# Graph network, filter pass: node perceptron, residual, norm and table store woven into the edge loop

## The chip, the cores and the metric

One core of one Trainium2 chip. The metric is the device time of one execution in microseconds (us).

## What is computed

Four graph layers run over 6250 nodes (128 features) and 100000 edges sorted by destination; each adds its output to x, and each begins with a layer norm and a relu. The change touches the third layer and the norm of the fourth:

```python
# third layer (L2): ssp(v) = softplus(v) - log 2
h = relu(layernorm(x))
hn = h @ W_node.T + b_node
ef = ssp(ssp(e @ W_e1.T + b_e1) @ W_e2.T + b_e2)     # e: 100000 x 128 edge features
agg = segment_sum(hn[src] * ef, dst)
x = x + (ssp(agg @ W_fc1.T + b_fc1) @ W_fc2.T + b_fc2)
# head of the fourth layer
h = relu(layernorm(x))                                # gathered by source in the fourth pass
```

## The kernel before, in words

Nodes are padded to 6656 = 13 groups of 512 (`GN`, `k.NG`), edges to 98 chunks of 1024 (`k.NC`; 8 tiles of 128). Every engine runs its own program; semaphores order them. `both_paths` takes a narrow path where the edges of each tile fall into a window of 16 nodes and those of each chunk into 128, which `setup_phase` finds out (L176 to L179); else a wide path that goes through all chunks once per window of 128 nodes.

`filter_edges` (L1626) is the third layer's edge pass. GpSimd gathers the source rows (`gather_freed`, L1067): per chunk eight indirect DMAs into one of 8 row buffers; before a chunk it waits for `rows_free`, and between its quarters for the marks `filt1_ready`, `onehot_ready`, `soft_ready` of chunks five to seven back. The first turn of eight chunks is paced by the landing of its own gathers (`gather_paced`). SyncE loads 512 KB of edge features per chunk (`load`, L1670), two chunks ahead. The other engines walk through positions i with `skewed`, each handling parts of neighbouring chunks in a fixed order:

- TensorE: `second_product(i)`, `first_product(i + 2)` into the single buffer `z1` (two banks), once `z1_free` tells that the filter of chunk i + 1 has read it; `sums(i - 1)` adds the messages into the window with one-hot columns.
- ScalarE: `first_low(i + 1)` and `second_low(i)`, each absolute value, exponential, logarithm over 1024 columns.
- VectorE: `to_messages(i - 1)` (soft, then a wait for the gathered rows, then message in two halves), `first_filter(i + 1)`, `add(i - 2)` (window into `acc`), `make(i)` (one-hot).

Behind it come two stages with barriers between them. `filter_output` (L2610) loads the weights and x, adds the bias on GpSimd, and runs the perceptron over the 13 groups: product (L2644), softplus in passes of ScalarE (L2670 to L2675), mid (L2686), product (L2651), residual (L2696), row statistics (L241). `norm_phase` (L244) forms mean, variance and their root, then per group writes relu(norm) (L349, or on VectorE L300), stores it to the table in DRAM and transposes it into `m.hT` (L362, L306). Then `mixed_sum_edges`, the fourth pass, gathers from that table (L847, L881) and loads the whole of it (L1359).

Of the kernel before, what the change touches and what calls it, by code (L numbers as in the profile page):

```python
# [7 lines left out]
P = 128  # L8
# [7 lines left out]
ROUND, GATHERED = 5, 3  # L16
IN_SETUP, IN_TABLES, IN_MAXIMA = 14, 30, 20
# [30 lines left out]
def lookup_gathers(step):  # L48

    return step * 17 // 8  # L50

# [61 lines left out]
def setup_phase(nc, k, m, early):  # L113

    T, NP, N = k.T, k.NP, k.N
    with ExitStack() as ctx:
# [16 lines left out]
        with nc.Block() as block:  # L133
# [20 lines left out]
            def _(v):  # L154
# [23 lines left out]
                ch.step(v.tensor_tensor(most[:, 0:1], most[:, 2:3], most[:, 3:4], ALU.mult))  # L178
                ch.add(v.tensor_copy(m.narrow_i[:], most[0:1, 0:1]))  # L179
# [1446 lines left out]
def filter_edges(nc, k, m, acc):  # L1626
# [3 lines left out]
    with ExitStack() as ctx:  # L1630
# [15 lines left out]
        agg = [ctx.enter_context(nc.psum_tensor(f"e2_agg{n}", [P, 512], F32)) for n in range(2)]  # L1646
        consts, start, windows = sem("consts"), sem("start"), sem("windows")
# [6 lines left out]
        def walk(eng, wide, slots, per_window=None, ring=RING):  # L1654
            if not wide:
                skewed(eng, k.NC, lambda turn, j: At(k, None, turn, j, ring), slots, ring)
            else:
                with eng.Fori(0, k.NW) as w:
                    skewed(eng, k.NC, lambda turn, j: At(k, w, turn, j), slots)
                    if per_window:  # L1660
                        per_window(w)

        with nc.Block() as block:
            @block.sync
            def _(sp):
# [8 lines left out]
                both_paths(sp, m, lambda wide: over_chunks(sp, k, wide, load))  # L1674
                sp.wait_ge(consts, 64)

# [9 lines left out]
            def _(pe):  # L1686
# [6 lines left out]
                def path(wide):  # L1693
# [32 lines left out]
                    walk(pe, wide, [(0, second_product), (2, first_product), (-1, sums)])  # L1726
# [3 lines left out]
            def _(act):  # L1730
# [20 lines left out]
                both_paths(act, m, lambda wide: walk(act, wide, [(1, first_low), (0, second_low)]))  # L1751

            @block.vector
            def _(v):
# [22 lines left out]
                def path(wide):  # L1777
# [25 lines left out]
                    def add(at):  # L1803
# [5 lines left out]
                    walk(v, wide, [(-1, to_messages), (1, first_filter), (-2, add), (0, make)],  # L1809
                         lambda w: next_window(v, m, windows, w), RING2)  # L1810
# [304 lines left out]
class Node:  # L2115
# [11 lines left out]
    def sem(self, n):  # L2127
        return new_semaphore(self.nc, self.m, self.name + n)
# [481 lines left out]
def filter_output(nc, k, m, acc):  # L2610

    NG = k.NG
    with ExitStack() as ctx:
        a = Node(nc, ctx, k, m, "o2_")
        w1, w2, b1, bias = a.sb("w1", [P, P]), a.sb("w2", [P, P]), a.sb("b1", [P, 1]), a.sb("bias", [P, P])
        low, top = [a.sb(f"low{b}", [P, GN]) for b in range(2)], [a.sb(f"top{b}", [P, GN]) for b in range(2)]
        mid = [a.sb(f"mid{b}", [P, GN]) for b in range(2)]
        z_ps, y_ps = [a.ps(f"z{b}") for b in range(2)], [a.ps(f"y{b}") for b in range(2)]
        loaded, biased, z_ready, abs_ready, exp_ready, low_ready = (
            a.sem(n) for n in ("loaded", "biased", "z_ready", "abs_ready", "exp_ready", "low_ready"))  # L2620
        top_ready, mid_ready, y_ready, y_taken, measured = (a.sem(n) for n in ("top_ready", "mid_ready", "y_ready", "y_taken", "measured"))
        x_loaded = [a.sem(f"x_loaded{n}") for n in range(len(slabs(k)))]
        with nc.Block() as block:
            @block.sync
            def _(sp):
                for t, d in ((w1, k.dram["Wf1T"]), (w2, k.dram["Wf2T"]), (b1, k.dram["b_fc1"].unsqueeze(1)), (bias, k.dram["b_fc2"].partition_broadcast(P))):
                    sp.dma_start(t[:], d).then_inc(loaded, 16)
                load_x(sp, k, m, k.dram["x_dram"], x_loaded)
                sp.wait_ge(loaded, 64)

            @block.gpsimd
            def _(pool):
                pool.wait_ge(loaded, 64)
                add_bias(pool, k, m, bias, x_loaded, biased)

            @block.tensor
            def _(pe):
                pe.wait_ge(loaded, 64)

                def first(g):  # L2640
                    if g >= 2:
                        pe.wait_ge(abs_ready, g - 1)
                        pe.wait_ge(top_ready, g - 1)
                    pe.matmul(z_ps[g % 2][:], w1[:], acc[:, g * GN:(g + 1) * GN], start=True, stop=True).then_inc(z_ready, 1)  # L2644

                def second(g):
                    if g >= 2:
                        pe.wait_ge(y_taken, g - 1)
                    pe.wait_ge(mid_ready, g + 1)
                    for b in range(G4):  # L2650
                        ins = pe.matmul(y_ps[g % 2][:, b * P:(b + 1) * P], mid[g % 2][:, b * P:(b + 1) * P], w2[:], start=True, stop=True)  # L2651
                    ins.then_inc(y_ready, 1)

                first(0)
                first(1)
                for g in range(NG):
                    if g + 2 < NG:
                        first(g + 2)
                    second(g)

            @block.scalar
            def _(act):
                act.preload_act_table_set("natural_log_exp_and_others")
                act.wait_ge(loaded, 64)
                for g in range(NG):
                    t = low[g % 2]
                    act.wait_ge(z_ready, g + 1)
                    if g >= 2:
                        act.wait_ge(mid_ready, g - 1)
                    act.activation(t[:], z_ps[g % 2][:], ACT.Abs, bias=b1[:]).then_inc(abs_ready, 1)  # L2670
                    act.activation(top[g % 2][:], z_ps[g % 2][:], ACT.Relu, bias=b1[:]).then_inc(top_ready, 1)
                    act.wait_ge(abs_ready, g + 1)
                    act.activation(t[:], t[:], ACT.Exp, scale=-1.0).then_inc(exp_ready, 1)
                    act.wait_ge(exp_ready, g + 1)
                    act.activation(t[:], t[:], ACT.Ln, bias=1.0).then_inc(low_ready, 1)  # L2675

            @block.vector
            def _(v):
                v.wait_ge(loaded, 64)

                def middle(g):
                    v.wait_ge(low_ready, g + 1)
                    v.wait_ge(top_ready, g + 1)
                    if g >= 2:
                        v.wait_ge(y_ready, g - 1)
                    v.scalar_tensor_tensor(mid[g % 2][:], low[g % 2][:], -LOG2, top[g % 2][:], ALU.add, ALU.add).then_inc(mid_ready, 1)  # L2686

                def measure_x(g):
                    v.wait_ge(y_taken, g + 1)
                    measure_rows(v, m, g, measured)  # L2690

                def to_x(g):
                    v.wait_ge(y_ready, g + 1)
                    v.wait_ge(biased, g + 1)
                    x = m.x[:, g * G4:(g + 1) * G4, :]
                    v.tensor_tensor(x, x, y_ps[g % 2][:].rearrange("p (b d) -> p b d", b=G4), ALU.add).then_inc(y_taken, 1)  # L2696

                for g in range(NG):
                    middle(g)
                    if g >= 1:  # L2700
                        to_x(g - 1)
                    if g >= 2:
                        measure_x(g - 2)
                measure_x(NG - 2)
                to_x(NG - 1)
                measure_x(NG - 1)
                v.wait_ge(measured, G4 * NG)


# [71 lines left out]
def build(nc, k):  # L2781
# [11 lines left out]
    with ExitStack() as whole:  # L2793
# [70 lines left out]
        with ExitStack() as layer:  # L2864
# [63 lines left out]
```

## Time and profile before

| | us |
|---|---|
| median of 3 runs | 4267.64 (4254.4, 4267.64, 4267.8) |
| span of the profiled execution, first to last instruction | 4263.1 |
| filter pass, first gather to last add | 2463 to 3477 |
| perceptron and norm, to the next pass's first gather | 3477 to 3549 |
| fourth pass and its perceptron | 3549 to 4263 |

The profile lists the span alone; the execution's own time isn't given beside it, and the three runs lie 8.7 us below to 4.7 us above the span. PE is TensorE (PEld its weight loads), DVE VectorE, ACT ScalarE, POOL GpSimd, SP SyncE. An idle time is put down to what ended it; "issue" is time in which the engine waited for nothing that the profile shows. TensorE's granted clock is given as a share of 2.4 GHz.

### The profile page before, as it was taken

How to read it: one execution, taken by the hardware profiler on the slowest of the kernel's cores; microseconds unless marked ns; L12 is line 12 of the kernel's file. 1: busy time of each engine (PE TensorE's matmuls, PEld its weight loads, DVE VectorE, ACT ScalarE, POOL GpSimd, SP SyncE). 2: the span in 40 equal slices, each digit the busy share in tenths (PEclk: the TensorE clock that was granted, in tenths of full speed). 3: DMA queues.
4: the chain of work that ended last, by engine and by line, in shares of the span. 5: the costliest groups of instructions: out<-in, count | busy, mean ns of one | idle time of the engine just before them, and what ended most of it. 6: DMA issues, size and time to landing. Idle time of an engine off the chain costs nothing. (4 is left out here: it accounts for less than half of the span.)

```text
span 4263.1 us, 76891 instructions
## 1 busy us (share of the span) xinstructions
PE 3642.8 (85%) x20694; PEld 3005.7 (71%) x20695; DVE 2123.1 (50%) x6556; ACT 1407.9 (33%) x1961; POOL 2813.3 (66%) x2929
## 2 busy tenths in 40 slices
PE   3849999998589999999998868888888875999997
PEld 1639999997458888888888845555565643877775
DVE  4864444443555555555556744444444446444442
ACT  2310000000231111111115756666666655444441
POOL 4667777777257777777741067777777755777772
PEclk8655555555675555555558987777777776999998
DMA  4731211111463222222223233333333323111112
GB/s 145 240 121 53 54 54 54 54 54 53 131 220 80 76 80 77 79 80 76 79 51 101 58 115 105 101 101 105 101 106 100 106 74 90 52 51 51 51 51 52
DMA packets 259298, 371.09 MB, mean 87 GB/s; under 512 B 53950, under 2 KB 180469, under 8 KB 258933
## 3 DMA queue, kind: packets, MB, share of 16 engines
q0 software_dynamic: 90624, 185.78, 15.9%
q1 hardware_dynamic: 167865, 179.51, 13.8%
q10 hardware_dynamic: 576, 3.15, 0.2%
q8 instruction: 90, 1.47, 0.1%
q14 instruction: 143, 1.17, 0.1%
HBM read 322.48 MB, written 45.75 MB: 86 GB/s over the span
## 5 line engine op out<-in xcount | busy, mean ns | idle before, releaser
L881 POOL DMA_INDIRECT m_rows<-table,e_idx x1048 | 1006.8, 961 | 329.1 <-issue 291.6
L881 POOL DMA_INDIRECT m_hT<-table,e_idx x560 | 535.0, 955 | 169.6 <-issue 143.2
L881 POOL DMA_INDIRECT e_rows<-table,e_idx x480 | 462.1, 963 | 144.7 <-issue 142.0
L1264 PE MATMUL e_agg<-e_weights,m_ones 128*128 128x32 f32 x1568 | 481.7, 401 | 0.0
L1264 PEld LDWEIGHTS e_agg<-e_weights,m_ones 128*128 128x128 f32 x1568 | 428.4, 333 | 0.0
L1701 PE MATMUL e_z<-e_edge,e_w 128*128 128x512 f32 x392 | 262.0, 804 | 171.7 <-DVEq L1782 158.1
L881 POOL DMA_INDIRECT m_more<-table,e_idx x336 | 320.7, 955 | 102.0 <-issue 82.6
L1590 PE MATMUL e_out<-e_counts,e_nodes 128*128 128x256 bf16 x2964 | 380.3, 278 | 0.0
L1930 PE MATMUL e_x<-e_key,e_rows_T 128*128 x1568 | 373.3, 420 | 2.5 <-DMA e_key<-key_dram 2.5
L1432 ACT ACTIVATE e_counts<-e_count 128x832 bf16<-128x832 f32 x304 | 262.4, 864 | 314.7 <-PE e_count L1583 314.7
L1930 PEld LDWEIGHTS e_x<-e_key,e_rows_T 128*128 128x128 f32 x1568 | 352.4, 330 | 8.9 <-issue 5.6
L1590 PEld LDWEIGHTS e_out<-e_counts,e_nodes 128*128 128x128 bf16 x2964 | 296.3, 100 | 77.9 <-issue 5.2
L1712 PEld LDWEIGHTS e_z<-e_w,e_filt 128*128 128x128 f32 x1568 | 256.1, 255 | 49.8 <-issue 49.8
L1712 PE MATMUL e_z<-e_w,e_filt 128*128 128x128 f32 x1568 | 280.9, 352 | 0.0
L1263 PE MATMUL e_agg<-e_weights,m_more 128*128 128x16 f32 x896 | 264.3, 375 | 13.5 <-DVEq L1232 8.2
L1701 PEld LDWEIGHTS e_z<-e_edge,e_w 128*128 128x128 f32 x392 | 88.6, 251 | 262.4 <-DVEq L1782 162.6
L1263 PEld LDWEIGHTS e_agg<-e_weights,m_more 128*128 128x128 f32 x896 | 242.2, 330 | 32.4 <-issue 32.4
L1189 ACT ACTIVATE e_pl<-e_diff 128x8 f32<-128x8 f32 x98 | 20.6, 210 | 738.3 <-DVE e_diff L1223 738.3
L1891 ACT ACTIVATE e_p<-e_p 128x32 f32<-128x32 f32 x98 | 22.5, 229 | 695.6 <-DVEq L2059 695.6
L1723 PE MATMUL e_agg<-e_onehot,e_message 128*128 128x16 f32 x1568 | 226.7, 288 | 9.9 <-DVE e_message L1794 9.9
L1954 PEld LDWEIGHTS e_agg<-e_weights,m_hT 128*128 128x128 f32 x928 | 197.4, 323 | 47.0 <-issue 47.0
L1723 PEld LDWEIGHTS e_agg<-e_onehot,e_message 128*128 128x128 f32 x1568 | 217.0, 222 | 17.8 <-issue 10.2
(326 smaller groups left out, 6934.9 us busy)
## 6 DMA issues: line engine op xcount, KB each, us to landing
e_edge<-edge_T SPq DMA_DIRECT2D x98, 512.0 KB
lu_place<-lo_dram SPq DMA_DIRECT2D x49, 512.0 KB
e_key<-key_dram SPq DMA_DIRECT2D x98, 256.0 KB
m_rows<-table,e_idx POOLq DMA_INDIRECT x1088, 2.5
key_dram<-key_out SPq DMA_DIRECT2D x13, 1024.0 KB, 4.8
table<-m_rows SPq DMA_DIRECT2D x39, 256.0 KB, 2.3
m_hT<-table,e_idx POOLq DMA_INDIRECT x608, 2.5
e_rows<-table,e_idx POOLq DMA_INDIRECT x528, 2.5
```

What stands on the lines that cost most here:

```text
L881: pool.indirect_dma_start(rows[:, t, :], None, table, bass.IndirectOffsetOnAxis(ap=idx[:, t:t + 1], axis=0)).then_inc(landed[t * len(lande ...
L1189: act.activation(pl[b][:, :, 0], diff[:], ACT.Exp).then_inc(p_ready, 1)
L1263: pe.matmul(to[:, 0, cols], s.rows[at.r][:, t, :], both[:, t, 0, :], start=False, stop=False)
L1264: ins = pe.matmul(to[:, 1:3, cols], m.ones[:], both[:, t, :, :], start=False, stop=(t == C - 1))
L1432: act.activation(counts[at.b][:, :, t * W_NARROW:(t + 1) * W_NARROW].rearrange("p (h n) w -> p h n w", h=2), count_ps[t % 2][:, :, 0:PART] ...
L1590: ins = pe.matmul(out_ps[b][:, 0:L * W_NARROW], nodes[:, part, block_no, :], counts[b][:, block_no, :], start=(i == 0), stop=(i == 3 * NB ...
L1701: ins = pe.matmul(z1[:, cols], w1[:], edge[at.b][:, cols], start=True, stop=True)
L1712: ins = pe.matmul(z2[at.b][:, cols], filt1[at.b][:, cols], w2[:], start=False, stop=(t % G4 == G4 - 1))
L1723: ins = pe.matmul(agg[at.b][:, ds(rel[t], W)], message[at.b][:, t * P:(t + 1) * P], s.onehot[at.b][:, t * W:(t + 1) * W], start=False, sto ...
L1891: act.activation(p[:], p[:], ACT.Exp).then_inc(p_ready, 1)
L1930: ins = pe.matmul(to[:, q * HEADS * W:(q + 1) * HEADS * W], rows_T[:, t, :], key[at.b][:, :, ds(rel[t], W)], start=True, stop=True)
L1954: ins = pe.matmul(to[:, :, ds(rel[t], W)], s.rows[at.r][:, t, :], part[:, q * HEADS * W:(q + 1) * HEADS * W], start=False, stop=(t == C - 1))
```

## The change

`filter_output` and the third `norm_phase` go. `filter_edges` gets the table and `m.hT` as its accumulator, and does their work itself by groups of 512 nodes. A new walk, `woven`, goes through the positions in turns of eight; in turn g + 1 the eight positions j = 0 to 7 carry, behind the edge work, one step each of node group g, whose window sums are complete by then:

| j | TensorE | ScalarE | VectorE |
|---|---|---|---|
| 0 | | | bias onto x |
| 1 | first node product into `z1` | | z out of `z1`, top |
| 2 | | softplus, three passes | |
| 3 | | | mid |
| 4 | second node product into `z1` | | residual out of `z1` |
| 5 | | log and exp for 1/deviation | statistics, mean, variance |
| 6 | | relu(norm), four blocks | shift |
| 7 | transposes into `z1` | store of 256 KB to the table | copy into `m.hT` |

At j = 1, 4, 7 TensorE's order becomes `second_product`, node product, `sums`, a wait for `product_taken`, `first_product`. Eleven groups are woven in; the last two run as a pair behind the loop. x and the weights are loaded by SyncE behind the fourth edge load. The narrow path now also asks that the chunks lie far enough ahead of the groups. The root is replaced by exp(-0.5 log(.)).

```diff
+PER_GROUP = 8
+def woven_groups(k):
+    return (k.T // C - 4) // PER_GROUP
@@ setup_phase
+                begins = m.base_f[:, first_tile:first_tile + groups * PER_GROUP * C].rearrange("p (g t) -> p g t", t=PER_GROUP * C)[:, :, 0]
+                room = span[:, 0, 0:groups]
+                ch.step(v.tensor_copy(room, m.iota_i[:, 0:groups]))
+                ch.step(v.tensor_scalar(room, room, 1.0, float(GN), ALU.add, ALU.mult))
+                ch.step(v.tensor_tensor(room, begins, room, ALU.is_ge))
+                ch.step(v.tensor_reduce(most[:, 2:3], room, AX.X, ALU.min))
+                ch.step(v.tensor_tensor(most[:, 0:1], most[:, 0:1], most[:, 2:3], ALU.mult))
+def woven(eng, count, place, slots_of, period, before=None):
+    full = (count - 4) // period
+    def position(turn, i):
+        j = i - 2 - period * full if isinstance(turn, int) else i - 2
+        group = full - 1 if isinstance(turn, int) else turn - 1
+        plain = isinstance(turn, int) and not 0 <= j < period
+        for offset, body in slots_of(None if plain else j):
+            if offset is None:
+                body(group)
+            elif not isinstance(turn, int) or 0 <= i + offset < count:
+                body(place(turn, i + offset))
+    for i in range(-2, 2 + period):
+        position(0, i)
+    if before is not None:
+        before()
+    with eng.Fori(1, full) as turn:
+        for i in range(2, 2 + period):
+            position(turn, i)
+    for i in range(2 + period * full, count + 2):
+        position(0, i)
@@ filter_edges, SyncE
+                    for n in range(RING):
+                        load(At(k, None, 0, n))
+                    load_nodes()
@@ TensorE
+                    def node_first(g, bank=0):
+                        pe.matmul(z1[:, bank * 512:bank * 512 + GN], wf1[:], acc[:, ds(g * GN, GN)], start=True, stop=True).then_inc(product_ready, 1)
+                        def group_step(g):
+                            chunks = g * PER_GROUP + (PER_GROUP + j + 5)
+                            pe.wait_ge(z1_free, min(chunks, k.NC + 1) if isinstance(g, int) else chunks)
...
+                        def group_taken(g):
+                            pe.wait_ge(product_taken, g * 3 + (j // 3 + 1))
+                        plain = [(0, second_product), (2, first_product), (-1, sums)]
+                        if j in (1, 4, 7):
+                            return [plain[0], (None, group_step), plain[2], (None, group_taken), plain[1]]
@@ ScalarE
+                def node_deviation(g, bank=0):
+                    act.wait_ge(norm_chain, g * NORM + NORM)
+                    act.activation(node_rstd[:, bank, :], node_mv[:, bank, :, 1], ACT.Ln, bias=m.eps[:]).then_inc(log_ready, 1)
...
+                    step = {2: node_soft, 5: node_deviation, 6: node_rows, 7: node_store}.get(j)
@@ VectorE
+                    def node_bias(g, bank=0):
+                        v.tensor_tensor(x_of(g), x_of(g), bf2[:].unsqueeze(1).to_broadcast([P, G4, P]), ALU.add).then_inc(biased, 1)
+                    def node_take(g, bank=0):
+                        v.tensor_scalar(node_z[bank][:], z1[:, bank * 512:bank * 512 + GN], bf1[:], None, ALU.add).then_inc(node_z_ready, 1)
+                        v.wait_ge(node_z_ready, g + 1)
+                        v.sem_inc(product_taken, 1)
+                        v.tensor_scalar(node_top[bank][:], node_z[bank][:], 0.0, -LOG2, ALU.max, ALU.add).then_inc(node_top_ready, 1)
+                        step = {0: node_bias, 1: product(0, node_take), 3: node_middle, 4: product(1, node_to_x), 5: node_norm, 6: node_shifts,
+                                7: product(2, node_turned)}.get(j)
@@ build
-            acc = sbuf(layer, "acc2", [P, k.NP])
-            filter_edges(nc, k, m, acc)
-            filter_output(nc, k, m, acc)
-            norm_phase(nc, k, m, "n3_", k.table[3])
+        filter_edges(nc, k, m, m.hT, k.table[3])
```

## Rows read from the trace of the kernel before

**Rows 1.** Windows: us, busy us (count) by engine, clock, DMA share, GB/s.

```profile
2500.00:2600.00 100.00, 87.11 (x444) 61.09 (x442) 50.46 (x71) 74.00 (x72) 73.41 (x76) 0.85 0.38 112
3000.00:3100.00 100.00, 84.97 (x384) 61.68 (x383) 42.22 (x59) 59.95 (x58) 76.07 (x81) 0.75 0.35 104
```

**Rows 2.** Groups by line, GpSimd, 2550 to 3460: busy us, mean ns, idle before.

```profile
L881 POOL DMA_INDIRECT m_rows<-table,e_idx x361 | 350.2, 970 | 110.0 <-issue 110.0
L881 POOL DMA_INDIRECT e_rows<-table,e_idx x352 | 340.2, 966 | 105.7 <-issue 103.9 <-POOL e_idx L1075 1.8
```

**Rows 3.** Waits of VectorE, 2560 to 3460: us in total, times, longest.

```profile
DVE e_message L1794 <- DMA m_rows<-table,e_idx: 163.1, 44, 5.3
```

**Rows 4.** Timeline of about one position: start, us, engine, line, count, [idle before].

```profile
3008.54 1.96 PE L1723 MATMUL e_agg<-e_onehot,e_message 128*128 128x16 f32 x16
...
3014.33 1.28 DVE L1780 SCALAR_TENSOR_TENSOR e_filt<-e_z,e_neg_b,e_low 128x1024 f32<-128x1024 f32 x1 [0.24 <-DVE e_message L1794]
...
3015.73 2.81 PE L1701 MATMUL e_z<-e_edge,e_w 128*128 128x512 f32 x4 [2.71 <-DVEq L1782]
...
3017.20 0.29 DVE L1145 TENSOR_TENSOR e_onehot<-m_iota_f,m_place_f 128x128 f32<-128x128 f32 x1 [0.24 <-DVE m_acc L1806]
...
3018.68 3.59 PE L1723 MATMUL e_agg<-e_onehot,e_message 128*128 128x16 f32 x16
```

**Rows 5.** Timeline of VectorE near the loop's begin: two softs, five chunks apart.

```profile
2514.03 1.23 DVE L1787 SCALAR_TENSOR_TENSOR e_soft<-e_z,e_low 128x1024 f32<-128x1024 f32 x1 [2.37 <-ACT e_low L1740]
...
2549.64 1.22 DVE L1787 SCALAR_TENSOR_TENSOR e_soft<-e_z,e_low 128x1024 f32<-128x1024 f32 x1 [0.49 <-ACT e_low L1740]
```

**Rows 6.** Timeline from the last add to the next pass's first gather.

```profile
3476.84 0.29 DVE L1806 TENSOR_TENSOR m_acc<-m_acc,e_agg 128x128 f32 x1 [2.21 <-PE e_agg L1723]
...
3486.35 1.22 PE L2644 MATMUL o_z<-m_acc,o_w 128*128 128x512 f32 x1 [9.64 <-DMA o_bias<-b_fc]
...
3523.42 0.87 DVE L241 BATCH_NORM_STATS2 m_rows<-m_x 128x6 f32<-128x128 f32 x4
3524.82 0.25 DVE L193 TENSOR_TENSOR n_mv<-m_rows 128x52 f32<-128x52 f32 x1 [0.53 <-PEq L2623]
...
3526.30 0.18 DVE L200 TENSOR_SCALAR n_mv<-n_mv 128x52 f32<-128x52 f32 x1
...
3545.43 0.69 DVE L306 COPY m_hT<-n_t_ps 128x512 f32<-128x512 f32 x1 [0.21 <-PE n_t_ps L362]
...
3549.36 0.96 POOL L847 DMA_INDIRECT m_rows<-table,m_src_idx  x1 [0.63 <-issue]
```

**Rows 7.** Groups by line, whole span; last, the page's DMA issues (landing).

```profile
L349 ACT ACTIVATE m_rows<-m_x,n_shift,n_rstd 128x128 f32<-128x128 f32 x116 | 45.7, 480 | 4.5 <-DVE n_shift L291 2.4 <-DMA table<-m_rows 1.8
L2651 PE MATMUL o_y<-o_w,o_mid 128*128 128x128 f32 x104 | 14.7, 284 | 7.2 <-DVE o_mid L2686 7.0
L2673 ACT ACTIVATE o_low<-o_low 128x512 f32<-128x512 f32 x13 | 8.2, 627 | 0.0
...
table<-m_rows SPq DMA_DIRECT2D x39, 256.0 KB, 2.3
```

**Rows 8.** Timeline, head of the fourth pass: table load and GpSimd's paced gathers.

```profile
3549.53 0.70 SPq L1359 DMA_DIRECT2D e_counts<-table  x1
...
3559.25 0.94 POOL L847 DMA_INDIRECT m_rows<-table,m_src_idx  x1 [4.82 <-DMA m_rows<-table,m_src_idx]
...
3566.87 0.94 POOL L847 DMA_INDIRECT m_rows<-table,m_src_idx  x1 [2.92 <-DMA m_rows<-table,m_src_idx]
```

**Rows 9.** Timeline, same place: a gather begun during a two-operand VectorE pass.

```profile
3569.57 1.88 DVE L1478 TENSOR_TENSOR e_counts<-e_counts,e_nodes 128x1664 f32<-128x1664 f32 x1
3570.26 2.00 POOL L847 DMA_INDIRECT m_rows<-table,m_src_idx  x1 [0.30 <-issue]
```

**Rows 10.** Page, span in 40 slices of 106.6 us: TensorE busy, granted clock, in tenths.

```profile
PE   3849999998589999999998868888888875999997
...
PEclk8655555555675555555558987777777776999998
```

More of the change, by code:

```diff
@@ L1623, in _, with filter_edges @@
                 both_paths(pe, m, lambda wide: wide_path() if wide else narrow())
-def filter_edges(nc, k, m, acc):
+def filter_edges(nc, k, m, acc, table):
     E = C * P
@@ L1652, in filter_edges, with walk, weave, pairs @@
         filt1_ready, soft_ready, message_ready, onehot_ready = (sem(n) for n in ("filt1_ready", "soft_ready", "message_ready", "onehot_ready"))
[L1654 to L1661, printed above, removed]
+        def walk(eng, slots_of, per_window=None, ring=RING):
+            with eng.Fori(0, k.NW) as w:
+                skewed(eng, k.NC, lambda turn, j: At(k, w, turn, j), slots_of(None))
+                if per_window:
+                    per_window(w)
+        def weave(eng, slots_of, before=None):
+            woven(eng, k.NC, lambda turn, j: At(k, None, turn, j, RING2), slots_of, PER_GROUP, before)
+        def pairs(wide):
+            first = 0 if wide else woven_groups(k)
+            return [range(g, min(g + 2, k.NG)) for g in range(first, k.NG, 2)]
         with nc.Block() as block:
@@ new lines, in path @@
+                    if wide:
+                        walk(pe, slots_of)
+                        pe.wait_ge(node_loaded, 64)
+                    else:
+                        weave(pe, slots_of, lambda: pe.wait_ge(node_loaded, 64))
+                    pe.wait_ge(z1_free, 1 + k.NC * (k.NW if wide else 1))
+                    pe.wait_ge(s.added, k.NC * (k.NW if wide else 1))
+                    for pair in pairs(wide):
+                        for n, product in enumerate((node_first, node_second, node_turn)):
+                            for bank, g in enumerate(pair):
+                                if n == 0 and bank == 0 and g:
+                                    pe.wait_ge(product_taken, 3 * g)
+                                if n:
+                                    pe.wait_ge(product_taken, 3 * pair[0] + len(pair) * (n - 1) + bank + 1)
+                                product(g, bank)
@@ new lines, in path @@
+                def path(wide):
+                    (walk if wide else weave)(act, slots_of)
+                    for pair in pairs(wide):
+                        node_soft_pair(pair)
+                        for bank, g in enumerate(pair):
+                            node_deviation(g, bank)
+                        for bank, g in enumerate(pair):
+                            node_rows(g, bank, pair[0])
+                            node_store(g, bank)
+                    act.wait_ge(h_stored, 16 * (k.NG + 1))
@@ L1753, in _ @@
+                act.sem_inc(h_stored, 16)
+                both_paths(act, m, path)
             @block.vector
@@ new lines, in nodes_loaded @@
+                    def nodes_loaded():
+                        v.wait_ge(node_loaded, 64)
+                        v.wait_ge(x_loaded, 16 * len(slabs(k)))
+                    if wide:
+                        walk(v, slots_of, lambda w: next_window(v, m, windows, w))
+                        nodes_loaded()
+                    else:
+                        weave(v, slots_of, nodes_loaded)
+                    for pair in pairs(wide):
+                        finish(pair)
+                    v.wait_ge(product_taken, 3 * k.NG)
@@ L2607, in _ @@
                 v.wait_ge(measured, G4 * NG)
[L2610 to L2707, printed above, removed]
```

140 lines of the change are left out of this document (134 added, 6 removed).

## The prediction

> **What bounds the kernel now.** The change touches one pass of four and the stages behind it, so I first cut the span into stretches. In the steady edge loop of the filter pass (second line of [rows 1]) no engine is full: TensorE 85%, ScalarE 60%, VectorE 42%. GpSimd shows 76%, but its groups in that loop [rows 2] show what that means: 713 gathers of 0.97 us, each preceded by 0.30 us in which GpSimd waited for nothing that the profile shows. That is (350.2 + 340.2 + 110.0 + 105.7) / 713 = 1.271 us per gather, 10.17 us per chunk of eight, and 81.4 us per eight chunks. GpSimd issues without a pause, so this is the pace of the loop. The waits of VectorE confirm it [rows 3]: it waits for gathered rows in 44 of 88 chunks for 163.1 us (3.7 us each; the other 44, on the other half of the row buffers, look alike). When the loop begins, several chunks are gathered already, and the consumers then run at their own pace: from the first soft shown to the fifth after it [rows 5] it is (2549.64 - 2514.03) / 5 = 7.12 us per chunk. So there are 10.17 - 7.12 = 3.05 us of slack per chunk, 24.4 us per eight, and GpSimd may be some six chunks ahead before a full row buffer stops it (`gather_freed` asks for the filter five chunks back).
>
> Behind the loop stands a tail in which no gather runs. The last window is added at 3476.84 + 0.29 = 3477.13; the first copy out of the node perceptron can't begin until weights have been loaded (first product 3486.35); the last transposed block is copied at 3545.43 + 0.69 = 3546.12, and the next pass's first gather starts at 3549.36 [rows 6]. From the last add to that gather are 72.2 us, all of it on the path, since the next pass gathers from the table that the tail writes.
>
> **The change, part by part.** *Removed:* two stages of 13 groups and the barrier between them, with their loads of weights and x at the head: 3546.12 - 3477.13 = 69.0 us. The 3.2 us from there to the first gather stay.
>
> *Left behind the loop:* 98 chunks give (98 - 4) // 8 = 11 woven groups; groups 11 and 12 are done as one pair after the last add. Its chain, from rows of the same operations [rows 6, 7]: the two first products, each two records of up to 1.22 us with TensorE at 1.2 GHz, about 4.0 with the semaphore; taking the second out of the bank 0.7 (a 512-wide VectorE pass is 0.69); from there five more ScalarE passes of 0.63 behind the first (absolute value, two exponentials, two logarithms, in turns), with waits 3.5; mid 0.8; second product of the second group, eight records, 2.3 to 3.3 since the first group's stands ahead; then VectorE does residual and norm for both in turn: 0.7 + 0.2 + 0.87 + (3526.30 + 0.18 - 3524.82 = 1.66) + 0.2 = 3.6 each, the first of them beside the second's product, so 1.8 + 3.6; logarithm, exponential and shift 1.2; rows of both groups, 8 x 0.48 less overlap, 3.9; store, 0.7 to issue [rows 8] and 2.3 to land (the transposes and copies run beside it). In sum 4.0 + 0.7 + 3.5 + 0.8 + 2.8 + 5.4 + 1.2 + 3.9 + 3.0 = 25.3 us. With TensorE at 2.4 GHz it is about 22, with every wait at its longest 30. Gain of the tail: 69.0 - 25.3 = 43.7 us, between 39 and 47.
>
> *Woven work in the loop, on engines with slack.* Per group of eight chunks: VectorE bias, z, top, mid, residual, statistics, shift, copy, about 5 x 0.69 + 0.5 + 3.0 + 0.2 = 7 us; ScalarE 3 x 0.63 + 2 passes of at most 0.48 + 4 x 0.48 = 4.8 us and one DMA issue of 0.7 [rows 7, 8]; TensorE two records, eight records and four transposes, 3 us at 2.4 GHz. It lies under the 24.4 us of slack. The waits matter more. The product of a node step goes into `z1`, so at three positions of eight TensorE does node product, sums, and only then, after `product_taken`, the next first product. In one position of before [rows 4] filter ends at 3015.61, first product starts at 3015.73, and the sums follow it (1.96 us at 2.4 GHz, 3.59 at 1.2); make ends at 3017.49, 1.9 us after filter, so the taking (0.69) is over before sums and the wait `group_taken` itself costs little. The first product is held by node product plus sums with clearing: 3.3 us at 2.4 GHz, 6.2 at 1.2. Behind it queue second product, then ScalarE's low parts and the filter of the next chunk; the latter has 3 us of slack and one further position gives 3 more, so a hold is made up before the next one, three positions on. The other new wait is ScalarE's on `norm_chain` at j = 5, about 3 us behind VectorE's statistics; the first low part is queued behind it, again within two positions' slack. GpSimd isn't touched by any of it. I take 0; if the cover is gone, the rival below prices it.
>
> *x and weights loaded in the loop's first turn:* 6656 rows of 512 B, 3.4 MB, in the queue right behind the fourth edge load, while GpSimd's first turn is paced by the landing of its own gathers. The trace has the twin of it at the head of the next pass: the whole table, 3.4 MB, loaded beside paced gathers, stops GpSimd for 4.82 and 2.92 us instead of 0.30 each [rows 8], 7.1 us lost. GpSimd is the bound, so I take 7; bounds 0 (other traffic may hide it) and 10. The edge load queued behind it on SyncE comes later, at most by as long as x takes; the consumers are ahead of the gathers there and win back 3 us per chunk, before GpSimd meets a full row buffer: nothing, and part of the 10 if not.
>
> *VectorE against GpSimd.* A gather that starts while VectorE adds two SBUF operands lasts longer: 2.00 us at 3570.26, where such an operation of 1.88 us had begun 0.69 us before [rows 9]; undisturbed 0.94 [rows 8]. In the loop only the message has such operands at full width, and the mean is 0.968 [rows 2], 0.03 x 8 = 0.22 us per chunk for its two passes of 0.69: 0.11 per pass. A pass of 0.69 hit at random would cost 0.69/1.25 x 0.345 = 0.19. New per group are two such passes (bias, which leaves GpSimd's own tail for VectorE, and mid), some seven small ones of 0.2 and one scalar operation of at most 0.69: 2 x 0.19 + 0.15 + 0.1 = 0.63 us, x 11 = 7 us. Bounds 0 (they may fall between the starts) and 1.5 per group, 16 us. The Trainium skill, "SBUF — State Buffer", section "Who interferes with whom", speaks against this part: a VectorE instruction with two SBUF inputs contends with a GpSimd instruction that reads SBUF, and the later one blocks fully until the first ends. By that rule, each full-width pass costs whatever remains of it, which the 2.00 us gather bears out and the mean over the loop's gathers softens; the sum would be the upper bound, 16 instead of 7.
>
> *Setup:* five small VectorE operations more in a chain, about 0.25 us each as at the norm's head [rows 6]: 1 us, bounds 0 and 1.5. Table store: eleven transfers of 256 KB that land in 2.3 us [rows 7], spread over the loop, on ScalarE's queue instead of SyncE's: nothing waits for them but the next use of the buffer, eight chunks later.
>
> *Sum:* -43.7 + 7 + 7 + 1 = -28.7 us on the profiled span, 4263.1 to 4234.4. The span is 4.5 us under the median of the runs (4267.64), well inside their spread of 13, so I put the difference on the median: **4239 us**. The bounds give -47 at best and -39 + 10 + 16 + 1.5 = -11.5 at worst: 4221 to 4256.
>
> **The rivals.** (A) *The consumers become the bound.* Eight chunks at their own pace are 57.0 us; three holds add 9.9 (2.4 GHz) to 18.6 (1.2 GHz), ScalarE's node work and its wait 8. That is 75 to 83.6 against 81.4, if nothing overlaps. At the upper end 11 x 2.2 = 24 us of the gain are lost: 4263. For it: the holds are in the cycle of `z1`, which is single. Against it: the granted clock rises when TensorE is busier, 0.85 in the stretch at its own pace against 0.75 [rows 1].
>
> (B) *Slower: the clock falls.* TensorE's work in the loop is 0.85 x 0.75 x 10.17 = 6.5 us per chunk at full clock, with the node products 6.9. If the holds break it up so that the granted clock falls to 0.60, TensorE alone needs 6.9/0.60 = 11.5 us per chunk, 92 per eight: 11 x 10.6 = 117 us more, 4356. It passes the old time where eight chunks take over 81.4 + 28.7/11 = 84 us, a clock of 0.66. For it: the first pass's edge loop (fourth to tenth slice) keeps 0.5 at 90% and more [rows 10], so load alone doesn't lift the clock, and there the products have 16 or 32 columns, as the sums here have. Against it: the node products are wide, and a held first product follows its predecessor without a gap.
>
> (C) *GpSimd pays more:* x and VectorE's passes both at their upper bounds, -43.7 + 10 + 16 + 1.5 = -16: 4252; with the longest tail chain 4256.
>
> (D) *It doesn't do what it says:* the narrow path now also asks that chunk 9 + 8g begins at node 512(g + 1) or later. For the reference's destinations the eleven margins are 64 to 82 nodes, so the path is taken; else an edge pass would take 52 windows x 98 chunks x 10 us, 52 ms. Under 1%.
>
> **How the numbers follow.** Chances: forecast (4221 to 4252) 0.65, C 0.11, A 0.13, B 0.11. A measurement of this kernel tells about 0.3% from no change, here 12.8 us: faster is under 4254.8. All of the forecast, most of C and a third of A lie there: 0.65 + 0.07 + 0.04 = 0.76, of which I move 0.03 to the middle for steps not seen: 0.73. Within: C 0.04, A 0.08 and these 0.03, 0.15. Slower: B and the end of A, 0.12. The range 4222 to 4263 holds the forecast, C and most of A.
>
> **What would show it.** Right: gathers in the loop still back to back, 10.2 to 10.3 us per chunk; VectorE still waiting for rows, though less; about 25 us from last add to the end of the pass; the gathers' mean up from 0.97 to about 1.0; GpSimd's first turn some 7 us longer. Wrong: VectorE waits for ScalarE or TensorE instead of rows at most chunks (A), the granted clock in the loop under 0.66 (B), a gather mean over 1.05 (C), or a last pair of 40 us, which would take half the gain.

## The result, and the profile after

4212.22 us (median of four, 4209.2 to 4215.1) against 4264.83 us (median of four, 4254.4 to 4267.8) for the kernel before on the same chip: ratio 0.9879, 95% interval 0.9865 to 0.9893, 52.6 us less. The forecast was 4239, its range 4222 to 4263: right in direction, with a gain nearly twice as large as forecast, below the range.

Windows of the steady loop after the change (columns as in [rows 1]), then GpSimd's groups by line, 2550 to 3440 us (as [rows 2]), then VectorE's waits, 2540 to 3440 us (as [rows 3]), and last two waits of the kernel before that [rows 3] leaves out, 2560 to 3460 us:

```profile
3000.00:3100.00 100.00, 86.69 (x402) 61.94 (x402) 49.85 (x80) 66.25 (x69) 76.51 (x81) 0.76 0.36 102
```

```profile
L922 POOL DMA_INDIRECT e_rows<-table,e_idx x352 | 341.0, 969 | 105.7 <-issue 101.8 <-POOL e_idx L1116 1.8 <-DVE e_onehot L1186 0.9
L922 POOL DMA_INDIRECT m_rows<-table,e_idx x346 | 335.9, 971 | 105.4 <-issue 103.0 <-DVE e_filt L1965 0.9 <-DVE e_onehot L1186 0.9
```

```profile
DVE e_filt L1965 <- ACT e_low L1872: 150.6, 68, 6.5
...
DVE e_message L1979 <- DMA m_rows<-table,e_idx: 73.1, 33, 5.0
DVE e_soft L1972 <- ACT e_low L1872: 49.9, 31, 4.2
DVE e_message L1979 <- DMA e_rows<-table,e_idx: 30.9, 21, 4.0
```

```profile
DVE e_message L1794 <- DMA e_rows<-table,e_idx: 159.6, 44, 5.4
...
DVE e_soft L1787 <- ACT e_low L1740: 56.4, 30, 3.4
```

GpSimd still issues back to back, and its gathers are no longer than before: 969 and 971 ns against 970 and 966 [rows 2]. VectorE works half of the time instead of 42%. Its waits for rows have shrunk to 73.1 + 30.9 = 104.0 us, from 163.1 + 159.6 = 322.7. Its waits for ScalarE have grown to 150.6 + 49.9 = 200.5 us, from 56.4: the filter, for which the trace of before shows no such wait, now waits for ScalarE 68 times in 88 chunks. The granted clock is 0.76, where it was 0.75.

The timeline from the last add to the next pass's first gather, which answers to [rows 6]:

```profile
3463.52 0.29 DVE L1991 TENSOR_TENSOR m_hT<-m_hT,e_agg 128x128 f32 x1 [2.20 <-PE e_agg L1804]
3463.91 3.75 PE L1809 MATMUL e_z<-m_hT,e_wf 128*128 128x512 f32 x4 [0.53 <-issue]
...
3484.01 0.38 ACTq L1918 DMA_DIRECT2D table<-e_node_h  x1
...
3485.25 0.69 DVE L2032 COPY m_hT<-e_z 128x512 f32<-128x512 f32 x1 [1.48 <-PE e_z L1821]
3491.88 0.82 POOL L1405 IOTA e_counts<- 128x832 int32 x1 [36.25 <-POOLq L101]
...
3493.36 1.00 POOL L888 DMA_INDIRECT m_rows<-table,m_src_idx  x1 [0.66 <-issue]
```

Last add to last copy: 3485.94 - 3463.81 = 22.1 us. From there to the first gather 7.4 us instead of 3.2. The second store has only been issued at 3484.01, and ScalarE waits for it to land; that is over at 3487.62, where it branches out of the narrow path (L842), 1.7 us after the last copy. Then another 2.8 us go by until its drain ahead of the barrier (L1721, at 3490.42). VectorE needs as long for the same way: 2.9 us here, 2.7 us behind the last add of the kernel before (branch L801 at 3477.27, drain L1663 at 3480.06), but only 0.2 us at the end of its norm stage (L276), which has no two paths. Why it takes that long no run shows. Together 29.55 us instead of 72.2.

To see where all of it went, I split the time at four marks, from the start times of the gathers: the filter pass's first gather, its 65th (the end of the paced turn), the end of its last, and the first of the next pass. Profiles of one kernel differ by several us in the first column, so means are given, with their spread; "as before" is eight profiles of kernels that execute the work of before there (the kernel before itself and seven below), "as after" three.

| kernel | to the first gather | first 64 | other 720 | to the next pass |
|---|---|---|---|---|
| as before, mean of 8 | 2456.0 (2452.7 to 2463.2) | 88.0 | 919.5 | 81.9 |
| as after, mean of 3 | 2440.1 (2436.4 to 2443.1) | 93.7 | 920.0 | 38.2 |
| difference | -15.8 | +5.8 | +0.6 | -43.8 |

The sum is -53.3 us, against the 52.6 measured. The tail and the paced turn are near the forecast; the third column cost nothing that its spread (917.3 to 921.6) would show, where 7 us were forecast; and 15.8 us come from a stretch whose code the change, but for the five setup operations, leaves as it is.

### The profile page after: what moved, and what is told of

Same layout as the page of the kernel before. It is cut to its first block and busy times, and to the rows that moved or that the text cites. A ratio compares the mean times of both kernels' runs of the same rounds, so it can differ in the third digit from the quotient of the medians.

```text
span 4206.8 us, 77142 instructions
## 1 busy us (share of the span) xinstructions
PE 3638.6 (86%) x20694; PEld 3000.7 (71%) x20695; DVE 2146.0 (51%) x6675; ACT 1406.1 (33%) x1987; POOL 2780.8 (66%) x2916
## 5 line engine op out<-in xcount | busy, mean ns | idle before, releaser
L1631 PEld LDWEIGHTS e_out<-e_counts,e_nodes 128*128 128x128 bf16 x2964 | 297.3, 100 | 79.6 <-issue 6.3
L1793 PEld LDWEIGHTS e_z<-e_w,e_filt 128*128 128x128 f32 x1568 | 244.3, 245 | 51.5 <-issue 51.5
L1793 PE MATMUL e_z<-e_w,e_filt 128*128 128x128 f32 x1568 | 267.7, 341 | 0.0
L1804 PE MATMUL e_agg<-e_onehot,e_message 128*128 128x16 f32 x1568 | 235.2, 294 | 8.9 <-DVE e_message L1979 8.9
```

The source lines that it names most:

```text
L1631: ins = pe.matmul(out_ps[b][:, 0:L * W_NARROW], nodes[:, part, block_no, :], counts[b][:, block_no, :], start=(i == 0), stop=(i == 3 * NB ...
L1793: ins = pe.matmul(z2[at.b][:, cols], filt1[at.b][:, cols], w2[:], start=False, stop=(t % G4 == G4 - 1))
L1804: ins = pe.matmul(agg[at.b][:, ds(rel[t], W)], message[at.b][:, t * P:(t + 1) * P], s.onehot[at.b][:, t * W:(t + 1) * W], start=False, sto ...
```

## Experiments: the 16 us ahead of the filter pass

In the first two passes a gather that nothing disturbs takes 0.95 us with the kernel before and 0.94 us after. To the nanosecond, the most frequent length is 952 in the first pass and 955 in the second, against 944 in both; over 784 gathers in each pass that is 784 x (8 + 11) ns = 14.9 us. GpSimd's groups by line in the second pass, 1300 to 2150 us, first of the kernel before run again (`e1_before_again`), then of the changed kernel:

```profile
L881 POOL DMA_INDIRECT m_hT<-table,e_idx x385 | 368.2, 956 | 116.2 <-issue 96.9 <-DVE e_p L2057 7.6 <-PE e_agg L1954 5.5
```

```profile
L922 POOL DMA_INDIRECT m_hT<-table,e_idx x396 | 375.2, 947 | 119.6 <-issue 103.9 <-DVE e_top_row L2312 7.0 <-DVE e_p L2322 2.7
```

**Chance, or the setup.** `e1_before_again`: no edit.

> The kernel before, unchanged, run and profiled once more. Open is why the stretch ahead of the filter pass is 20.1 us shorter in the profile after (first gather of the pass at 2443.1 against 2463.2 us) although the change leaves that code alone; with it, an undisturbed gather of the first two passes takes 0.944 us there and 0.953 us here. Theory S (the gather's own length differs from one execution to the next, the two profiles just caught different ones): this profile may show 0.944 us and a filter pass that starts near 2443 us, and single runs of this kernel spread over 10 us or more. Theory P (it belongs to the program): 0.953 us again, the pass starts at 2463 us within 3, the ratio is 1.000.

`e2_setup_alone`, the kernel before with

```diff
+                ch.step(v.tensor_copy(room, m.iota_i[:, 0:groups]))
...
+                ch.step(v.tensor_tensor(most[:, 0:1], most[:, 0:1], most[:, 2:3], ALU.mult))
```

> The kernel before with the five setup operations of the change alone. My estimate in the prediction: +1 us, bounds 0 and 1.5, so about 1.000 of before. If the setup is what shortens the first two passes (theory P, part setup), the filter pass starts near 2443 us here and the whole is some 19 us faster, 0.9955. If not, it starts where that of the plain copy starts, plus 1 us.

`e3_no_setup`: the changed kernel without these lines.

> The changed kernel without the five setup operations (the condition that the nodes of a group are complete isn't tested; the narrow path is chosen by the two older conditions). Theory P, part setup: the filter pass starts at 2463 us again and the time is some 20 us above the changed kernel, 4232 us. If the setup has no part in it: 4211 us, 1 us less than the changed kernel, and the pass starts as early as in the profile after.

Measured: 1.0004 [0.9994, 1.0013], 0.9997 [0.9988, 1.0006] and 0.9881 [0.9866, 0.9896] of before. The two without the change have 0.95 us gathers and begin the filter pass at 2454.3 and 2454.5; `e3_no_setup` has 0.94 and 2440.8. So it belongs to the program, not to chance, and not to the setup. Chance has a share in it: the profile that I predicted from, at 2463.2, is the latest of the eight.

**The table's place, the programs' sizes, the layout.** The code of GpSimd's first two passes is the same in both kernels; what differs is what stands around it.

```diff
# e5_tables_reversed (before)
-    k.table = [nc.dram_tensor(f"table{n}", (NP, P), F32).ap() for n in range(4)]
+    k.table = [nc.dram_tensor(f"table{n}", (NP, P), F32).ap() for n in (3, 2, 1, 0)][::-1]
# e6_dead_code (before; the same on VectorE with 395 memsets)
+                    if wide:
+                        for n in range(770):
+                            pe.matmul(z1[:, 0:512], w1[:], edge[0][:, 0:512], start=True, stop=True)
# f6_act_dead_code (before)
+                    if wide:
+                        for n in range(217):
+                            act.activation(low1[0][:], low1[0][:], ACT.Abs)
# f1_sums_in_hT (before)
-            acc = sbuf(layer, "acc2", [P, k.NP])
+            acc = m.hT
# f4_pool_dead_code (after), g1_dead_code_in_before (into soft)
+                    if wide:
...
+                        for n in range(31):
+                            pool.memset(node_low[0][:], 0.0)
```

> The kernel before with its four tables placed in DRAM in the reverse order, nothing else. The runs so far: with the three kernels that have the change a gather undisturbed takes 0.94 us in all four passes, with the three that don't 0.95 us in the first two and 0.94 us in the last two, and GpSimd's own program for the first two passes is the same byte for byte in both. Theory T (the place of the table that is read decides): now the first two passes show 0.94 us and the last two 0.95 us; the time changes by -1500 x 10 ns + 1200 x 10 ns, about -3 us. Theory not T: 0.95, 0.95, 0.94, 0.94 as before, ratio 1.000.

> The kernel before with 98 KB of TensorE instructions and 25 KB of VectorE instructions more, in the wide branch that isn't taken: about what the change adds to these two engines' programs. Nothing more is executed. Theory Z (size or place of the programs decides the length of the first passes' gathers): 0.94 us in all passes, the filter pass starts some 14 us earlier than in the copy of before (2454), and the ratio is 0.9965. If not: 0.95 us in the first two, ratio 1.000.

> The kernel before with 217 ScalarE instructions more in the wide branch that isn't taken, so that ScalarE's program has the size that it has after the change (106880 bytes). Theory C (the size of ScalarE's program, or what lies behind it): 0.94 us in all passes, ratio 0.9965. Else 0.95 us in the first two and ratio 1.000.

> The kernel before with the filter sums in hT instead of a buffer of their own (as the change has them), nothing else. Asked: why an undisturbed gather of the first two passes takes 0.95 us in every kernel without the change and 0.94 us in every one with it. Theory M (the layout of SBUF in the filter pass): 0.94 us in all passes, ratio 0.9965. Else 0.95, 0.95, 0.94, 0.94 and ratio 1.000.

> The changed kernel with 31 GpSimd instructions more in the wide branch that isn't taken, so that GpSimd's program has the size that it has before (336000 bytes). Theory S (the size of GpSimd's program): 0.95 us in the first two passes, 15 us slower than the changed kernel, ratio 0.9915 of before. Else 0.94 us in all passes and ratio 0.988.

> The kernel before with 31 GpSimd instructions more in the branch that isn't taken, the thirteen additions executed as before. If the additions decide (their execution or their presence): 0.95 us in the first two passes and ratio 1.000. If any shift of what follows in GpSimd's program changes the gathers: 0.94 us and 0.9965.

Measured: 1.0001, 1.0002, 0.9995, 1.0002 for the first four and 0.9996 for `g1_dead_code_in_before`, each interval within 0.0016 of 1, all with 0.95 us; `f4_pool_dead_code` 0.9869 [0.9840, 0.9898] with 0.94. None of these decides.

**The additions on GpSimd.** The kernel before adds the bias of the residual in thirteen GpSimd additions in three places: behind the first, the second and the third (filter) pass. The change moves the last thirteen to VectorE.

```diff
# f2_bias_by_vector (before, filter_output; h1: in softmax_output, h2: in attention_output)
-                add_bias(pool, k, m, bias, x_loaded, biased)
+                add_bias(v, k, m, bias, x_loaded, biased)
# g3_adds_not_taken (f2, GpSimd in the branch that isn't taken)
+                        for n in range(13):
+                            pool.tensor_tensor(soft[:, 0:512], low1[0][:, 0:512], low1[1][:, 0:512], ALU.add)
# g2_pool_adds_in_after (after, behind the gathers; h3_one_add_in_after: range(1))
+                for n in range(13):
+                    pool.tensor_tensor(spare[:, n, :, :], wf1[:].unsqueeze(1).to_broadcast([P, G4, P]), bf2[:].unsqueeze(1).to_broadcast([P, G4, P]), ALU.add).then_inc(spared, 1)
```

> The kernel before with the bias of the residual added by VectorE instead of GpSimd in the stage behind the filter pass (the change does this too). Theory G (GpSimd's thirteen additions or its program, 896 bytes shorter): 0.94 us in the first two passes, and they are some 14 us shorter. Else 0.95 us as before. In the stage itself a few us either way.

> The kernel before with the bias added by VectorE (0.94 us in the first two passes), and thirteen GpSimd additions in the branch that isn't taken. If their presence in the program decides: 0.95 us again, ratio 1.002. If their execution does: 0.94 us, ratio 0.999.

> The changed kernel in which GpSimd also executes thirteen additions of 128x512 with broadcast operands behind its last gather of the filter pass (result not used). If the execution of such additions decides: 0.95 us in the first two passes, 15 us slower than the changed kernel, ratio 0.9915 of before. Else 0.94 us and 0.988, with at most a few us in the tail.

> The changed kernel with one GpSimd addition executed behind the last gather of the filter pass instead of thirteen. If one is enough: 0.95 us in the first two passes and the filter pass begins near 2455 us. If the number matters: 0.94 us and 2441 us, and the time of the changed kernel within 2 us.

> The kernel before with the thirteen additions behind the second pass on VectorE instead of GpSimd; those behind the first and the third pass stay. If the number executed decides (26 instead of 39): 0.94 us in the first two passes. If those behind the filter pass decide: 0.95 us as before.

> The kernel before with the thirteen additions behind the first pass on VectorE instead of GpSimd; those behind the second and the third pass stay. If the number executed decides: 0.94 us in the first two passes. If those behind the filter pass decide: 0.95 us as before.

| kernel | additions executed behind pass | undisturbed gather in passes 1, 2, 3, 4 | filter pass begins | ratio to before |
|---|---|---|---|---|
| before | 1, 2, 3 | 0.95, 0.95, 0.94, 0.94 | 2456.0 (mean) | 1 |
| f2 | 1, 2 | 0.94 in all | 2445.3 | 0.9993 [0.9982, 1.0004] |
| g3 | 1, 2 | 0.94 in all | 2442.1 | 0.9990 [0.9979, 1.0001] |
| after | 1, 2 | 0.94 in all | 2440.1 (mean) | 0.9879 |
| g2 | 1, 2, 3 | 0.95, 0.95, 0.94, 0.94 | 2453.1 | 0.9935 [0.9912, 0.9957] |
| h3 | 1, 2, one behind 3 | 0.95, 0.95, 0.94, 0.94 | 2457.8 | 0.9921 [0.9891, 0.9951] |
| h1 | 1, 3 | 0.95, 0.95, 0.95, 0.94 | 2458.6 | 1.0027 [1.0016, 1.0038] |
| h2 | 2, 3 | 0.95, 0.95, 0.95, 0.94 | 2455.3 | 1.0012 [1.0001, 1.0024] |

The same view of the second pass for `f2_bias_by_vector`, then for `h3_one_add_in_after`; last, one gather of the filter pass of `h1_second_bias_by_vector` from its timeline:

```profile
L881 POOL DMA_INDIRECT m_hT<-table,e_idx x397 | 374.9, 944 | 119.9 <-issue 113.7 <-DVE e_top_row L2047 2.4 <-DVE e_p L2057 2.4
```

```profile
L922 POOL DMA_INDIRECT m_hT<-table,e_idx x384 | 367.2, 956 | 115.9 <-issue 103.9 <-DVE e_logit L2306 5.8 <-DVE e_p L2327 1.8
```

```profile
2999.77 0.95 POOL L881 DMA_INDIRECT e_rows<-table,e_idx  x1 [0.30 <-issue]
```

What decides is shown: whether GpSimd executes an addition behind the filter pass. One of 1.27 us is enough. With it, gathers take 8 to 11 ns more from the start until the second place of additions has run (through pass 2 in before, through pass 3 in h1 and h2); without it, none does. The number of additions doesn't decide, since f2, h1 and h2 all execute 26. Whether another GpSimd instruction in that place would do the same isn't tested. `f2_bias_by_vector` begins the filter pass 10.7 us earlier and gives it back in the stage behind (91.4 us instead of 81.9, VectorE doing the additions). *How* additions at 3480 us lengthen gathers from 42 us on is open; an earlier execution that leaves something behind would fit, and no run shows it.

`g2_pool_adds_in_after` also missed my "few us in the tail": 51.9 us instead of 38.2. Its timeline:

```profile
3465.68 15.87 POOL L1768 TENSOR_TENSOR e_spare<-e_wf,e_bf 128x512 f32<-128x512 f32 x13
3468.85 13.26 DVE L1984 SCALAR_TENSOR_TENSOR e_message<-e_soft,m_rows 128x512 f32<-128x512 f32 x1 [6.60 <-DMA m_rows<-table,e_idx]
```

The first of the last two message passes, 0.69 us otherwise, ran 13.26 us, until 0.6 us after the additions' end; the second then took its usual 0.68. That is what the Trainium skill, "SBUF — State Buffer", section "Who interferes with whom", says of a VectorE instruction with two SBUF inputs against GpSimd: whoever comes later blocks fully. Here it stayed blocked to the end of a series of GpSimd instructions, not of one.

## Experiments: x in the first turn

`e4_late_x`, the changed kernel with x loaded behind the thirteenth edge load:

```diff
                     for n in range(RING):
                         load(At(k, None, 0, n))
-                    load_nodes()
+                    load_weights()
+                    for n in range(RING, 13):
+                        load(At(k, None, 0, n))
+                    load_nodes()
```

> The changed kernel with x loaded behind the thirteenth edge load, after GpSimd's first, paced turn, the weights where they were. My prediction put the price of x in the paced turn at 7 us (bounds 0 and 10); the profiles show 93.5 against 88.4 us for the first 64 gathers. If x is the cause: the first 64 gathers take 88.4 us again within 1, the loop behind it is unchanged (918 us within 2), and the time is 5 us under the changed kernel, 4207. Rival: the first turn is longer for another reason (the head of the block, the stores of the stage before), then it stays at 93 us and so does the time.

Waits of GpSimd for its own gathers in the paced turn, of the changed kernel, then of `e4_late_x`:

```profile
POOL m_rows L888 <- DMA m_rows<-table,e_idx: 11.6, 7, 3.4
...
POOL e_rows L888 <- DMA e_rows<-table,e_idx: 2.4, 4, 1.5
POOL e_rows L888 <- DMA m_rows<-table,e_idx: 2.4, 2, 1.7
```

```profile
POOL m_rows L888 <- DMA m_rows<-table,e_idx: 4.4, 5, 2.3
POOL e_rows L888 <- DMA e_rows<-table,e_idx: 3.0, 4, 1.2
POOL e_rows L888 <- DMA m_rows<-table,e_idx: 1.6, 1, 1.6
```

16.4 us of waits became 9.0; the kernel before has 10.0 in its paced turn. The first 64 gathers took 88.2 us as before the change, the other 720 stayed at 919.9. So x is the cause, and its price in that stretch 93.7 - 88.2 = 5.5 us. The time of the whole, 4202.39 us, 0.9870 [0.9855, 0.9885] of before, is the lowest median, but doesn't resolve it: `f4_pool_dead_code`, where x isn't moved, has 0.9869.

## Experiments: VectorE's passes and the slack of the consumers

`e7_two_sources` (`e8_one_source`: `v.tensor_scalar(spare[n][:], wf1..., 1.0, None, ALU.add)`), the changed kernel with

```diff
+                            for n in range(7):
+                                v.tensor_tensor(spare[n][:], wf1[:].unsqueeze(1).to_broadcast([P, G4, P]), bf2[:].unsqueeze(1).to_broadcast([P, G4, P]), ALU.add).then_inc(spared, 1)
```

> The changed kernel with seven VectorE additions more per woven group (128x512, both operands in SBUF, result not used), 77 in all, right behind the bias. It prices the contention that my prediction put at 0.19 us per such pass and 7 us in all, where the loop behind the first turn grew by only 1.7 us. At 0.19 us per pass the 720 gathers behind the first 64 take 77 x 0.19 = 15 us more than the 918 us of the changed kernel; at the 0.12 us that the bias's own stretched gathers show, 9 us more; if such passes cost GpSimd nothing, 0. Theory A (the consumers are near the bound): 77 x 0.69 = 53 us of VectorE work eat the slack of 1.2 us per chunk, and GpSimd waits for filter or soft.

> The same as the kernel with seven additions more, but with one operand in SBUF and a constant: as much VectorE time, no second source. If two sources are what a gather waits for, the loop keeps its 918 us within 2. If VectorE's time is what counts (theory A), it grows as much as with two sources.

Measured: 0.9972 [0.9960, 0.9985] and 0.9899 [0.9882, 0.9915] of before. By marks: the other 720 gathers 926.6 and 921.3 us, from there to the next pass 66.7 and 38.6. The added passes by line in both kernels, `e7_two_sources` first; then, in `e7_two_sources`, VectorE's waits for rows and the timeline of the softs of chunks 20 and 92, and of the last gather and the last add:

```profile
L2005 DVE TENSOR_TENSOR e_spare<-e_wf,e_bf 128x512 f32<-128x512 f32 x77 | 48.6, 699 | 0.0
```

```profile
L2005 DVE TENSOR_SCALAR e_spare<-e_wf 128x512 f32<-128x512 f32 x77 | 28.0, 432 | 0.0
```

```profile
DVE e_message L1981 <- DMA m_rows<-table,e_idx: 17.2, 6, 5.1
DVE e_message L1981 <- DMA e_rows<-table,e_idx: 4.8, 3, 2.0
```

```profile
2671.25 1.23 DVE L1974 SCALAR_TENSOR_TENSOR e_soft<-e_z,e_low 128x1024 f32<-128x1024 f32 x1 [1.42 <-ACT e_low L1873]
...
3445.25 1.22 DVE L1974 SCALAR_TENSOR_TENSOR e_soft<-e_z,e_low 128x1024 f32<-128x1024 f32 x1 [1.59 <-ACT e_low L1873]
...
3458.50 0.95 POOL L922 DMA_INDIRECT m_rows<-table,e_idx  x1 [0.30 <-issue]
...
3496.05 0.29 DVE L1993 TENSOR_TENSOR m_hT<-m_hT,e_agg 128x128 f32 x1 [2.19 <-PE e_agg L1805]
```

Two things follow. First, the contention costs (926.6 - 920.0) / 77 = 0.09 us per two-source pass, 0.06 to 0.12 with the spread of that column, and measured on passes seven in a row. That is half of the 0.19 that I had used. With one source the 921.3 us lie over my 918 within 2, but inside that spread, so nothing can be told; these passes also took only 28.0 us in all instead of 48.6, so they are no control of equal length.

Second, theory A holds for this kernel, but not where I had expected it: GpSimd doesn't wait, since eight row buffers let it run ahead, yet VectorE has all but stopped waiting for rows and falls behind. Eight chunks take the consumers (3445.25 - 2671.25) / 9 = 86.0 us, the gathers 926.6 / 90 x 8 = 82.4, and after the last gather 36.9 us go by until the last add instead of 8.2.

The consumers' own pace in the changed kernel can be read from its own trace, where for a while they were behind the gathers. The softs of chunks 16 and 32, then VectorE's waits for rows from 2632 to 2793 us:

```profile
2631.78 1.23 DVE L1972 SCALAR_TENSOR_TENSOR e_soft<-e_z,e_low 128x1024 f32<-128x1024 f32 x1 [3.25 <-ACT e_low L1872]
...
2793.22 1.22 DVE L1972 SCALAR_TENSOR_TENSOR e_soft<-e_z,e_low 128x1024 f32<-128x1024 f32 x1
```

```profile
DVE e_message L1979 <- DMA e_rows<-table,e_idx: 1.3, 2, 0.8
DVE e_message L1979 <- DMA m_rows<-table,e_idx: 0.9, 2, 0.5
```

Eight chunks took (2793.22 - 2631.78) / 2 = 80.7 us, at most 1.1 of them waits for rows: 79.6 to 80.7 us of the consumers' own, against the gathers' 920.0 / 90 x 8 = 81.8. Of the 24.4 us of slack per eight chunks, one to two are left. The added passes fit this: 48.6 / 11 = 4.4 us more per eight chunks make 84.0 to 85.1, near the 86.0, while `e8_one_source`, with 28.0 / 11 = 2.5 more, is at the edge and still kept the gathers' pace (921.3 us).

## Why the prediction was wrong, point by point

- *The step that failed most* is "The change touches one pass of four and the stages behind it": the stretch ahead of the filter pass was put at nothing without a reason. It became 15.8 us shorter, 14.9 of them by shorter gathers, which the runs tie to GpSimd's additions behind the filter pass. The prediction did name the edit that decides it ("bias, which leaves GpSimd's own tail for VectorE") and priced it only where it arrived. No row of before shows what the additions cost there; but its gathers undisturbed took 0.95 us in two passes and 0.94 in two, which the prediction passed over.
- *VectorE against GpSimd, +7*: the size failed. +0.6 in the loop, within its spread. 0.63 us per group was worked out with 0.19 us per pass plus small operations at 0.15; with 0.09 per pass the two passes make 0.2 per group, or 2 us for eleven. The lower bound, 0, was the better end, and the 0.11 per pass that the prediction read from its own rows was nearer than the 0.19 that it took. That 0.19, 0.69/1.25 x 0.345, already is a full block priced at a random start, so the 16 us don't follow from the rule of the Trainium skill cited there. The rule shows its force in `g2_pool_adds_in_after` (13.26 us), not against the gathers of this loop.
- *The bound* (GpSimd's pace, 10.2 us per chunk): right. Gathers back to back, VectorE still waiting for rows, though less.
- *Tail, 69.0 removed and 25.3 left*: right in sum, 29.55 us against 25.3 + 3.2 = 28.5, -43.8 of -43.7 by the means; that it fits so closely is in part luck. The chain up to the landed store took 23.8 us (3463.81 to 3487.62) instead of 25.3, and from there to the first gather 5.7 instead of 3.2, since the way from the narrow path's end to the barrier, 2.8 us, was counted among the things removed and stays.
- *x in the first turn, +7*: the mechanism was right, the size 5.8 (5.5 of it shown by moving x), within the bounds.
- *Waits and woven work, 0 within 24.4 us of slack*: right for the time, but barely, and by some luck. The woven work and its waits took nearly all of the slack: the consumers went from 57.0 us per eight chunks to 79.6 to 80.7, inside the 75 to 83.6 of rival A, against 81.8 of the gathers. The sign that the prediction gave for A, VectorE waiting for ScalarE at most chunks, is there (the filter 68 times in 88 chunks), beside 54 waits for rows; only A's loss isn't.
- *Setup, +1*: nothing that the runs can resolve (0.9997 [0.9988, 1.0006]).
- *The base*: I put the difference on a median of 4267.64; beside the change the kernel before had 4264.83, 2.8 us less.

Of the 26.8 us between 4239 and 4212.2, 2.8 are the base, 16.8 the first stretch with the setup, 6.4 VectorE's passes, 1.2 x; these are 0.4 us more than there is to share out, as the means have it. They rest on means of few profiles, so none is known to better than about 1 us, the first stretch to about 3. Of the rivals, A's loss of 24 us didn't come, B's clock is 0.76 instead of 0.60, C's bounds weren't reached, and D's wide path isn't taken.

## What to carry to other kernels

Work removed from a tail can be read off the timeline, here to a few microseconds, if what ends the pass and stays (the last store's landing, the way to the barrier) is kept apart from it; work hidden under slack needs the consumers' own pace summed with the new work, because GpSimd "still back to back" doesn't show how little is left: the waits of its consumers do. A transfer that shares a stretch with paced gathers was cheaper here a few chunks later. And compare the undisturbed length of the bounding instruction in every pass: where it differs between passes with the same code, something else sets it.

## What was not expected of the hardware

One GpSimd addition of 1.27 us behind the third pass lengthens every undisturbed gather of the first two passes from 0.94 to 0.95 us, 15 us of 4200; how is open. The sizes of the programs, the order of the tables in DRAM and additions that aren't executed do nothing to it. Additions of GpSimd issued back to back stretched one VectorE pass with two SBUF operands from 0.69 to 13.26 us.
